# A vision block on one core: one-pass relative positions, deferred loads, a new order of the first image, and loads issued by ScalarE

**Profiler page.** How to read it: one execution, slowest core, us unless ns; L and a number is a source line. 1 busy time by engine, 2 the same in 40 slices (tenths; PEclk the granted TensorE clock), 3 DMA queues, 4 the chain that set the end, 5 groups by cost and what they waited for, 6 DMA issues and landing times.

```text
span 900.5 us, 15570 instructions
## 1 busy us (share of the span) xinstructions
PE 775.0 (86%) x5670; PEld 677.1 (75%) x5670; DVE 457.3 (51%) x1114; ACT 334.8 (37%) x724; POOL 135.1 (15%) x241
## 2 busy tenths in 40 slices
PE   5359989989988998998899899886868899999990
PEld 3347867877877886887688688675757899999990
DVE  3172465675765767356576756655354422222223
ACT  5103134443442442334145244233336344444430
POOL 5000000001201111020112102102121321212210
PEclk9965789998997997589699799869989799999996
DMA  7890762102102111010211120073832111111116
GB/s 223 215 223 10 168 160 80 38 18 75 55 23 70 46 37 56 25 52 20 72 46 36 36 75 25 28 211 98 256 80 83 55 41 41 46 41 40 42 36 218
DMA packets 56032, 72.16 MB, mean 80 GB/s; under 512 B 6371, under 2 KB 45119, under 8 KB 55703
## 3 DMA queue, kind: packets, MB, share of 16 engines
q1 hardware_dynamic: 52550, 64.17, 26.2%
q0 software_dynamic: 3408, 7.02, 2.3%
HBM read 27.26 MB, written 23.17 MB: 56 GB/s over the span
## 4 chain that ended last, share of the span: by engine, by line
PE 72%; DVE 16%; issue 3%; SPq 2%; DMA 2%; ACT 2%; POOL 2%; DVEq 0%; ACTq 0%; POOLq 0%
PE ps L2070 8%; PE ps L1727 7%; PE ps L1728 6%; PE ps L1769 6%; PE ps L2053 6%; PE ps L2054 6%; PE ps L1912 3%; PE ps L1813 3%; PE ps L1885 3%; DVE max_rows_a L1212 3%; PE ps L1851 3%; PE ps L1936 3%; PE ps L1837 3%; DVE den L1232 3%; PE ps L1732 2%
## 5 line engine op out<-in xcount | busy, mean ns | idle before, releaser
L2053 PE MATMUL ps<-rows_t,w_tile 97*128 97x128 f32 x468 | 91.1, 276 | 2.1 <-DVE rows_t L1442 2.1
L2054 PE MATMUL ps<-rows_t,w_tile 96*128 96x128 f32 x468 | 90.5, 274 | 0.0
L2070 PE MATMUL ps<-w_exp,hid_t 128*128 x468 | 85.0, 333 | 1.9 <-DVE y_out L1450 1.4
L1274 DVE TENSOR_REDUCE max_b<-ps 128x3 f32<-128x384 f32 x96 | 48.9, 550 | 68.7 <-PE ps L1953 67.4
L1769 PE MATMUL ps<-s_q,rel_w 128*128 128x96 f32 x512 | 80.3, 319 | 2.1 <-DMA s_q<-staged_a 1.1
L1433 DVE COPY w_tile<-w_exp 96x768 f32 x39 | 21.7, 556 | 114.6 <-PE ps L2054 112.9
L2070 PEld LDWEIGHTS ps<-w_exp,hid_t 128*128 128x128 f32 x468 | 76.9, 194 | 3.4 <-issue 3.3
L1769 PEld LDWEIGHTS ps<-s_q,rel_w 128*128 128x128 f32 x512 | 73.8, 207 | 3.1 <-DMA s_q<-staged_a 1.7
L839 ACT ACTIVATE probs_a<-ps 98x392 f32<-98x392 f32 x96 | 47.9, 499 | 75.2 <-PE ps L1840 72.9
L2053 PEld LDWEIGHTS ps<-rows_t,w_tile 97*128 97x128 f32 x468 | 72.9, 191 | 3.0 <-DVE rows_t L1442 3.0
L2054 PEld LDWEIGHTS ps<-rows_t,w_tile 96*128 96x128 f32 x468 | 71.0, 191 | 0.0
(11 more groups left out here) (224 smaller groups left out, 1676.0 us busy)
## 6 DMA issues: line engine op xcount, KB each, us to landing
xs_dram<-blank SPq DMA_DIRECT2D x32, 388.0 KB, 8.9
w_exp<-in_e_w SPq DMA_DIRECT2D x16, 576.0 KB
ks_a<-staged_a SPq DMA_DIRECT2D x32, 192.0 KB, 3.4
qs_b<-staged_b SPq DMA_DIRECT2D x32, 192.0 KB, 3.0
ks_b<-staged_b SPq DMA_DIRECT2D x32, 192.0 KB, 3.2
tile_x<-xs_dram SPq DMA_DIRECT2D x39, 97.0 KB, 1.9
w_exp<-y_dram SPq DMA_DIRECT2D x8, 384.0 KB, 5.8
rel_w<-in_rel_tables SPq DMA_DIRECT2D x1, 1792.0 KB, 9.6
```

What stands on the lines that cost most here:

```text
L1274: ins = dv.tensor_reduce(max_b3[:, h, :], BANK_C[:, h % 3, 0:384].rearrange("p (a k) -> p a k", a=3), AX.X, ALU.max, negate=True).then_inc ...
L2053: pe.matmul(dst, w1_tile[t % 2][:, 0, cols], rows_t[t % 2][:, 0, :], start=True, stop=False)
L2054: ins = pe.matmul(dst, w1_tile[t % 2][0:DC, 1, cols], rows_t[t % 2][0:DC, 1, :], start=False, stop=True)
L2070: ins = pe.matmul(TILE_Y[:, 0:D], hid_t[t % 2][:, f, :], w_exp[:, bass.ds(e, 1), 2 * MLP + f * D:2 * MLP + (f + 1) * D].rearrange("p e d - ...
```

**Timings so far.**

| what | value |
| --- | --- |
| median of three runs | 907.41 us |
| the profiled execution | 902.76 us, span of its instructions 900.5 us |
| TensorE busy | 775.0 us (86% of the span) |
| VectorE busy | 457.3 us (51%) |
| ScalarE busy | 334.8 us (37%) |
| mean granted TensorE clock | 0.883 of full speed |
| first image, to the first score matmul | 54.67 us |
| one step with all four images (193 to 265) | 72.0 us |
| expert tiles (705 to 876) | 171.0 us |

**Computes.**

```
x  = x + proj(window_attention(layernorm(x)))        # layer 0, windows of 14x14, 12 heads of 16
     # scores = q k^T / 4 + rel_h(q)[row distance] + rel_w(q)[column distance]
x  = x + fc2(gelu(fc1(layernorm(x))))
t  = t + lin(causal_attention(layernorm(t)))         # layer 1, 12 heads of 16, 256 tokens
t  = t + sum over the 2 best of 8 experts of gate * (gelu(t w1 + b1) w2 + b2)
```

**Modification.**

1. **One-pass relative positions.** `s_q` and `rel_w` become float32r. The table shrinks from 128 to 64 columns, the slots hold the queries' high and low parts over a high and a low table, so each of the 32 products of an image is one float32r matmul with 64x96 results. The queries no longer pass through it: they go to `qs_a` by DMA, after GpSimd has put them in window order (`query_windows`, new).
2. **Values in image order.** `values_a` writes its result in three pieces instead of two, and `normalise_a` takes the same form as that of layer 1: transpose, 128x8 reciprocals, multiply, transpose. TensorE's next use of the bank waits for the first transpose (`dn_a`) and no longer for the end (`ot_a`).
3. **First image.** The DRAM round trip of the padded keys goes; `late_loads` move behind the queries, keys and first fills; the tables load in a compact form issued by ScalarE, which casts them (`tables_high`), and VectorE writes their low part (`tables_low`).
4. **The written order** of all five engines, in the steps and in `last`, is another one. `norm` is split into `sums_of` and `norm`. The fills of `xs_dram` are spread over three images, and the counts of the gating use bfloat16.

```diff
-            rel_w = sb("rel_w", [P, 2 * WS, P])
+            rel_w = sb("rel_w", [P, 2 * WS, SLOT], F32R)
-            s_q = sb("s_q", [P, PAIRS, TOK])
-            rel_sum = sb("rel_sum", [P, PAIRS, TOK])
+            s_q = sb("s_q", [P, PAIRS, TOK], F32R)
+            rel_sum = sb("rel_sum", [SLOT, PAIRS, TOK])
...
             def positions(bank, j, table, toks):
 
-                dst = bank[:, j * 96:(j + 1) * 96].rearrange("p (g x) -> p g x", g=PAIRS)
+                dst = bank[0:SLOT, j * 96:(j + 1) * 96].rearrange("p (g x) -> p g x", g=PAIRS)
                 return pe.matmul(dst, rel_w[:, table, :], toks, start=True, stop=True)
...
             def queries_in_a(i):
-                sp.wait_ge(qh_a, i + 1)
-                if i == 0:
-                    sp.wait_ge(rel_in, REL_IN)
-                for e in range(2):
-                    sp.dma_start(s_q[SLOT * e:SLOT * e + HD, :, :], staged_a[:, e, :]).then_inc(q_in_a, 16)
+                for low, ready in enumerate((qh_a, ql_a)):
+                    sp.wait_ge(ready, i + 1)
+                    for e in range(2):
+                        for part in range(2):
+                            first = SLOT * e + 2 * HD * part + HD * low
+                            sp.dma_start(s_q[first:first + HD, :, :].bitcast(F32), staged_a[:, 2 * low + e, :]
+                                         ).then_inc(s_in_a, 16)
+
+            def query_rows_in_a(i):
+                if i:
+                    sp.wait_ge(av_a, GROUPS * i)
+                for low, first in enumerate((HIGH, LOW)):
+                    sp.wait_ge(qw_a, 2 * i + low + 1)
+                    for twice in range(2):
+                        sp.dma_start(qs_a[first + twice:first + 2 * HD:2, :, :].bitcast(F32),
+                                     staged_a[:, 8 + 2 * low:10 + 2 * low, :]).then_inc(q_in_a, 16)
...
+            def query_windows(i):
+                for low, ready in enumerate((qh_a, ql_a)):
+                    gp.wait_ge(ready, i + 1)
...
+                    for dst, src in zip(win_order(staged_a[:, 8 + 2 * low:10 + 2 * low, :]),
+                                        window_pieces(yx(staged_a[:, 2 * low:2 * low + 2, :]))):
+                        ins = gp.tensor_copy(dst, src)
+                    ins.then_inc(qw_a, 1)
...
         @block.scalar
         def _(ac):
+            ac.wait_ge(blanked, 1)
+            for dst, src in rel_loads:
+                ac.dma_start(dst, src).then_inc(rel_in, 16)
+            for dst, src in row_loads:
+                ac.dma_start(dst, src).then_inc(rows_in, 16)
...
+            def tables_high(i):
+
+                if i == 0:
+                    ac.wait_ge(rel_in, REL_IN)
+                    ac.copy(rel_w[:, :, :], rel_raw[:, :, :]).then_inc(tables_set, 1)
...
+            def tables_low(i):
+
+                if i == 0:
+                    dv.wait_ge(tables_set, 1)
+                    for r in (REL, SLOT + REL):
+                        ins = dv.tensor_tensor(rel_w[r:r + REL, :, :], rel_raw[r:r + REL, :, :],
+                                               rel_w[r:r + REL, :, :].bitcast(F32), ALU.subtract)
+                    ins.then_inc(tables_set, 1)
...
             def normalise_a(g):
...
-                    dv.stream_shuffle(den[:, :], src, [HD] * 32).then_inc(dn_a, 1)
+                    dv.transpose(o_cols[:, :], BANK_Z[:, 0:TOK]).then_inc(dn_a, 1)
                     dv.wait_ge(dn_a, done)
-                    dv.reciprocal(den[:, :], den[:, :]).then_inc(rc_a, 1)
-                    dv.wait_ge(rc_a, done)
-                    for dst, val, d in zip(window_pieces(yx(o_a[:, g:g + 1, :])), win_order(src.unsqueeze(1)),
-                                           win_order(den[:, :].unsqueeze(1))):
-                        ins = dv.tensor_tensor(dst[:, 0], val[:, 0], d[:, 0], ALU.mult)
-                    ins.then_inc(ot_a, 1)
+                    after(dv.reciprocal(sums_a[:, :], blocks[:, :, HD]))
+                    after(dv.tensor_tensor(blocks[:, :, 0:HD + 1], blocks[:, :, 0:HD + 1],
+                                           sums_a[:, :].unsqueeze(2).to_broadcast([P, TOK // 32, HD + 1]),
+                                           ALU.mult))
+                    dv.transpose(o_a[:, g, :], o_cols[:, :]).then_inc(ot_a, 1)
...
                         if p > 2:
-                            pe.wait_ge(ot_a, GROUPS * i + p // 2 - 1)
+                            pe.wait_ge(dn_a, GROUPS * i + p // 2 - 1)
                         values_a(p // 2 - 1)
```

More of the change, by code:

```diff
@@ L371, in go @@
                         sp.wait_ge(blank_set, 1)
-                    each = FILLS // 8
-                    if i < 2:
-                        for n in range((4 * i + j) * each, (4 * i + j + 1) * each):
+                    if i < FILLED:
+                        part, parts = 4 * i + j, 4 * FILLED
+                        for n in range(FILLS * part // parts, FILLS * (part + 1) // parts):
                             rows = xs_dram[4 * P * n:4 * P * (n + 1)].rearrange("(k p) d -> p k d", p=P)
@@ L701, in last @@
                 tile_out(7)
+                for i in e:
+                    twins(i)
                 tile_out(8)
@@ L706, in last @@
                 tile_out(12)
+                for i in e:
+                    scatter(i)
                 tile_out(13)
@@ L783, in key_rows_set @@
                 if i == 0:
-                    ac.wait_ge(rows_in, 16)
-                    ac.copy(ks_a[REL:SLOT, :, :], key_rows(REL, KEYS))
-                    ac.copy(ks_b[REL:SLOT, :, :], key_rows(REL, TOK))
+                    ac.wait_ge(rows_in, ROWS_IN)
+                    ac.wait_ge(bias_in, BIAS_IN)
+                    ac.wait_ge(ones_set, 2)
+                    ac.copy(ks_a[0:SLOT, :, :], key_rows(0, SLOT, KEYS))
                     for t in (2, 3):
@@ L1118, in _, with after @@
         def _(dv):
+            steps_done = [0]
+            def after(ins):
+                steps_done[0] += 1
+                ins.then_inc(dve_step, 1)
+                dv.wait_ge(dve_step, steps_done[0])
             count = [0]
@@ L1526, in step @@
                     fc2(i)
-                for i in d:
-                    tables(i)
             def last(c, d, e):
                 for i in c:
+                    sums_for_b(i)
                     norm_b(i)
@@ L2019, in count @@
                 counts = routing(i)[1]
-                pe.matmul(counts, before[:, :], both[:, :, :].rearrange("p t e -> p (t e)"), start=True, stop=False)
+                pe.matmul(counts, before16[:, :], both[:, :, :].rearrange("p t e -> p (t e)"), start=True, stop=False)
                 pe.matmul(counts[:, NE:2 * NE], ones[:, :], both[:, 0, :], start=False, stop=False)
@@ L2075, in step @@
             def step(a, b, c, d):
+                for i in b:
+                    max_a(0)(i)
                 for i in d:
@@ L2200, in last @@
                     max_b_of(7)(i)
+                tile_transpose(1)
+                tile_fc1(0)(0)
+                for i in c:
                     max_b_of(8)(i)
```

747 lines of the change are left out of this document (436 added, 311 removed).

**After the run.** The edit saved 7.2% of the run time.

| | before | after |
| --- | --- | --- |
| median | 906.96 us (4 runs, 894.43 to 911.28) | 838.16 us (4 runs, 833.25 to 842.48) |
| ratio | | 0.928, 95% interval 0.917 to 0.940 |
| profiled execution (its span) | 902.76 us (900.5) | 835.81 us (834.0) |
| mean granted clock | 0.883 | 0.920 |

The account below looks back on a forecast made before the run. TensorE was taken as the engine to relieve, with a VectorE chain at each step's start. Six steps -41, step 1 -7, step 8 -3.6, first image -11, hand-over 0: -62.6 from 902.76 gives 840 us, range 812 to 872.

Parts of the forecast that it names:

- five signs: First scores at 41-46 us; position matmuls 60-110 ns; steps 64-66 us; no `rstd_b` stop at step start; tiles unchanged.
- First image: Start of the kernel: first score matmul at 43.7 us instead of 54.67, -11 us; ends -15 and -5.
- One-pass products: Relative positions in each step: 32 instructions instead of 64, 70 and 100 ns each, -6.1 us; ends 4.4 to 6.9.
- Values: Values of layer 0 in three pieces, one more round of 16 instructions: +1.0 us a step; ends 0 and 1.3.
- Start of a step: Two 1.08 us stops for GpSimd's reciprocal roots filled by rounds of maxima: -2.0 us a step; ends 0 and -2.6.
- more: Rival, 10%: half-clock matmuls at step starts partly reach full clock, 3 us more a step plus favourable ends, about 815 us.
- New wait: Next step's first maxima wait for query rows issued behind `store_t2`: +0.8 us a step; ends 0 and 3.
- Step 1: First step: pays more for positions at mean clock 0.64, but has no c and less at its start: -7 us.
- Step 8: Last step, without image a: -2.0, -2.6 and +1.0 make -3.6 us.
- Tiles: Expert tiles at the end: rows stay at 171 us; the hand-over before them taken as 0, ends -5 and +5.
- Slower: Rival, 4%: fewer matmuls between stalls keep every step at 1.2 GHz, as in step 5: 920 us.
- No one-pass gain: Rival, 4%: 32 position instructions cost what 64 do, strided reads binding them: about 883 us.

Follow-up runs that it names:

- both edits: The changed kernel with the tables in 128 packets of 3584 bytes and all three loads issued by SyncE instead of ScalarE: 828.72 us.
- the run with the products alone: The kernel before with float32r tables and queries, 32 position products an image instead of 64, old order: 892.90 us, beside 893.89 for the kernel before.
- the run that took it away: The changed kernel with SyncE issuing the next image's query rows ahead of the store of layer 1's result: 828.09 us.
- big packets: The changed kernel with the tables in 128 packets of 3584 bytes instead of 3584 of 128, still issued by ScalarE: 829.24 us.
- the hand-over: The changed kernel with four calls of the last part moved (tile 0's transpose and sending, tile 4's load, tile 2's finish): 833.03 us.
- the doubled products: The changed kernel with every position product issued twice, 64 instructions an image instead of 32: 847.17 us.
- the last combination: The changed kernel with 128-packet tables, SyncE's issue, query rows ahead of the store, last part reordered, layer 1's k earlier: 811.11 us, 0.911 of the kernel before.
- the kernel with SyncE's issue: The changed kernel with the loads of the relative tables and slot rows issued by SyncE instead of ScalarE, packets unchanged: 825.90 us.

**Why the prediction was right, and where it was not.**

The total was right because errors of 23 us in the first image and 13 in the tiles were met by as much in the steps, and a good part of that was luck: the slow clock of the last section stood in step 5 and in step 1 of this profile of the kernel before, 12.5 and 6.7 us, and in no step of this profile of the changed kernel. Of the five signs that the prediction gave for being right two came, the price of a product and the start of a step without a stop. The first score, the steps (62.0) and the tiles lay outside theirs, and one sign of being wrong came: the first scores waited 8.29 us for `q_rows_a`.

- **First image, the failed term.** "ScalarE then casts the table ...: 11.6" left out the issues themselves: 23.1 us of ScalarE. The fear that the tables land late and "ScalarE's own issues are slow" stood in the bounds, priced at 6 us and by the landing of 9.6 us in the earlier trace rows alone; none of its rows has a load of 128-byte packets, and none bounded it. Without the issues the image still takes 55, not 43.7: with both edits xt_a ends at 19.3 instead of 11.6, and the query rows land at 55.1, 8.4 us after their last issue (some 5 were taken) and 2.5 us after the split that was to end the image (TensorE waits 8.3 us for them, as in the changed kernel).
- **One-pass products.** 60 and 90 ns, where 70 and 100 were taken: 6.4 us of TensorE instead of 6.1. The figure of the Trainium skill, "TensorE: Matmul & The Clock Gate", section "LDWEIGHTS", gave an estimate of 53; the trace is above it. The row set against that figure gave no reason for a higher price, though: by the same figure its 128 columns would take 107 ns, and it took 80. Right as a size, and the stretch lost 7.0. But the reason was incomplete: the sum treats TensorE's time there as the bound, and in the old order it is not. The new order made it so.
- **Values** (+1.0): the attention stretch grew by 1.1, but mostly not for that reason: TensorE's busy time in it grew by 0.4 (the third round starts 0.13 us behind the second), the rest is waiting. **Start of a step** (-2.0): -2.1, no stop left.
- **Left as it is**: the 1.9 us between maxima and first scores. Before, 20 matmuls stand there, 5.05 us at a clock of 0.66; now 11 do, at 1.00. It is nearly all the clock: in the seventh step of the run with the products alone the same 20 took 3.36 us at 1.00. The prediction saw the half clock and gave it no price; it belongs to "more".
- **New wait** (+0.8): 1.2 in step 3, by the run that took it away. It does not lengthen the last stretch, because the gating's matmuls moved out of it (busy 5.39 before, 4.65 now).
- **Step 5** counted 85.46 us as a part of the kernel. Its attention stretch alone ran at half clock, 29.79 us for 17.31. That is 12.5 us of the profiled execution that no term of the sum removes; over other executions the kernel before lies between 886.74 and 911.28. **Step 1** (-7): -11.0, of which 6.7 are its attention, 24.20 us at half clock before and 17.46 now; in the later profile of the changed kernel, with the attention at half clock, step 1 took 64.98 us.
- **Step 8**: -3.6 forecast, -6.5 with the hand-over. **Tiles**: "the rows of the tiles stay" failed by 13.2 (8 to 13 over the profiles); the prediction looked at the matmuls' rows and not at who frees a tile buffer.
- **Rivals.** "More": a step did gain 3.2 us more than forecast, some 1.7 of it by the clock, but first image and tiles took that back. "Slower", by the clock: the mean clock rose to 0.920. "No one-pass gain": refuted by the 60 and 90 ns.

**What to carry to other kernels.**

A shorter operation is worth only what the order lets close up: before pricing it, ask which other engine's chain runs under it, and price the product and the order together, since here 0.5 to 1.9 us in one order and 5.7 in the other came from the same instructions. Count a load's packets before giving its issue to an engine that computes, and look for what queues behind it on that engine. Compare stretch by stretch even when the total is as forecast.

**What the runs showed of the hardware.**

One stretch, the attention of layer 0, at times runs almost whole at 1.2 GHz (granted clock 0.50 to 0.53). In a full step it then took 29.8 to 29.9 us instead of 17.3, in the old order (three profiles, one step in each). In step 1 it took 24.2 in the kernel before and 24.4 to 24.7 in the new order (six profiles of eleven, 17.5 to 17.8 in the others). Before, step 5 and what precedes it, and the same two stretches of step 6:

```profile
355.82:361.97 6.15, 6.15 (x19) 4.97 (x18) 1.55 (x7) 0.84 (x2) 0.00 (x0) 0.52 0.45 130
361.97:391.76 29.79, 29.79 (x204) 24.31 (x203) 11.66 (x25) 9.55 (x28) 0.00 (x0) 0.53 0.05 12
...
441.06:447.30 6.24, 6.24 (x20) 4.92 (x20) 1.80 (x10) 0.84 (x2) 0.00 (x0) 0.52 0.45 129
447.30:465.03 17.73, 17.30 (x202) 14.80 (x201) 10.91 (x25) 8.90 (x28) 0.00 (x0) 0.98 0.05 15
```

The changed kernel, step 1, in the first profile and in the later one:

```profile
80.45:83.70 3.25, 2.38 (x11) 1.40 (x12) 0.00 (x0) 0.36 (x1) 0.08 (x1) 1.00 0.11 26
83.70:101.16 17.46, 13.07 (x212) 10.98 (x212) 5.57 (x14) 8.76 (x28) 1.67 (x6) 0.96 0.25 47
```

```profile
80.65:84.43 3.78, 3.78 (x11) 2.34 (x12) 0.00 (x0) 0.36 (x1) 0.08 (x1) 0.50 0.02 4
84.43:108.83 24.40, 23.45 (x215) 18.57 (x213) 4.85 (x13) 9.42 (x28) 1.67 (x6) 0.50 0.19 33
```

The same instructions take 17.46 or 24.40 us. In both profiles TensorE began step 1 at half clock (0.54 and 0.50 over the 13.51 us of the maxima). In the first the clock had risen by the end of them; in the later one it stayed at half to the end of the attention, though TensorE worked almost without a stop. Work without a stop at half clock comes before each slow attention, but does not decide: in step 6 of the kernel before, 6.24 us of it were followed by an attention of 17.73 us at 0.98. So 7 us of a change of this size can come or go with one stretch: of the runs above, those with big packets, the hand-over and the doubled products and the last combination had it in step 1, and the kernel with SyncE's issue had not, which is why it has the lowest of its three times with the latest first score.

The prediction's page, the Trainium skill's "TensorE: Matmul & The Clock Gate", section "HAM oscillation", tells of idle time between bursts as what brings the slow clock. The start of step 1 agrees with it: TensorE stood idle for 8.29 us before it and began at half clock. An attention with TensorE busy for 29.79 of 29.79 us at 0.53 is not idle time, and the rows do not show what keeps it slow. What sets it the runs do not settle.
